# Recommender kernel: another order of the first two tiles and of the steady loop, with all weight chunks of tile 0 split

### What is the reference?

```python
B, M, N, D, C = (1024, 100, 5000, 256, 625)
b, n = (x.shape[0], W1.shape[1])
bipr = jnp.zeros((b, n + 1), jnp.float32)
bipr = bipr.at[jnp.arange(b)[:, None], x].set(1.0)
bipr = bipr[:, :-1]
h = bipr @ W1.T + b1
return h @ W2.T + b2
```

### Which lines change?

VectorE makes the four one-hot blocks of tile 0 in one go and cuts the digits of tile 1 after them; ScalarE widens the high digits of tile 0, VectorE all digits of tile 1. The second ids transfer is merged with the third. No chunk is left unsplit: tile 0 takes all 10 chunks from `w_parts`, and chunks 6 to 9 stand between the bursts of tile 1's counts. The warm-up falls from 20 to 14 matmuls. The one-hot blocks of later tiles are three instead of two (64, 32 and 32 rows). In the loop the counts of tile t+2 stand after 24, 31, 35 and 38 of the 40 matmuls instead of 11, 19, 28 and 35 (in the first pass after 26, 29, 34, 39 instead of 14, 22, 30, 36), the transpose stands after the first burst of counts, the second layer before the second, and ScalarE takes hT after the first burst's bits.

```diff
--- before.py
+++ after.py
@@ -21,20 +21,19 @@
 COUNT_STEPS = len(STEPS)
 BURSTS = COUNT_STEPS // COUNT_SLOTS
 FIRST_BLOCKS = [(0, 32), (32, 64), (64, 96), (96, 128)]
-BLOCKS = [(0, 64), (64, 128)]
-
+BLOCKS = [(0, 64), (64, 96), (96, 128)]
 
 
 CHUNKS = 10
 CHUNK_HI = HI // CHUNKS
-WHOLE_CHUNKS = [8, 9]
-
-FIRST_HI_BEFORE = [14, 22, 30, 36]
-HI_BEFORE = [11, 19, 28, 35]
-WARM_UP = 20
+
+
+FIRST_HI_BEFORE = [26, 29, 34, 39]
+HI_BEFORE = [24, 31, 35, 38]
+WARM_UP = 14
 KEEP_WARM = 8
 
-assert len(HI_BEFORE) == BURSTS and TILES % 2 == 0
+assert len(HI_BEFORE) == len(FIRST_HI_BEFORE) == BURSTS and TILES % 2 == 0
 assert CHUNK_HI * CHUNKS == HI and 11 * HI <= BANK
 
 
...
         y_ready = sem("y_ready")
         y_stored = [sem(f"y_stored{half}") for half in range(2)]
 
-        pieces = [(0, TILE), (TILE, 2 * TILE), (2 * TILE, BATCH)]
+        pieces = [(0, TILE), (TILE, BATCH)]
 
         def rows_of(t):
             return slice(t * TILE, (t + 1) * TILE)
@@ -127,22 +127,18 @@
         def chunk(c):
             return slice(c * CHUNK_HI, (c + 1) * CHUNK_HI)
 
-        def widen(copy, t):
-            for ints, to in ((lows_i, lows), (ids_i, highs)):
-                last = copy(to[:, rows_of(t), :], ints[:, rows_of(t)].unsqueeze(2).broadcast_to([IDS, TILE, 2]))
-            return last
+        def widen(copy, to, ints, t):
+
+            return copy(to[:, rows_of(t), :], ints.unsqueeze(2).broadcast_to([IDS, TILE, 2]))
 
         block = ctx.enter_context(nc.Block())
 
         @block.sync
         def _(sp):
             for c in range(CHUNKS):
-                if c < 2:
-                    lo, hi = pieces[c]
-                    sp.dma_start(ids_i[:, lo:hi], ids[:, lo:hi]).then_inc(ids_landed[c], 16)
-                if c == 4:
-                    lo, hi = pieces[2]
-                    sp.dma_start(ids_i[:, lo:hi], ids[:, lo:hi]).then_inc(ids_landed[2], 16)
+                if c in (0, 4):
+                    lo, hi = pieces[c // 4]
+                    sp.dma_start(ids_i[:, lo:hi], ids[:, lo:hi]).then_inc(ids_landed[c // 4], 16)
                 sp.dma_start(w1_s[:, chunk(c), :], w1[:, chunk(c), :]).then_inc(w_landed[c], 16)
             sp.dma_start(w2_s[:, :, :], w2).then_inc(small_landed, 16)
             sp.dma_start(b1_s[:, :], b1).then_inc(small_landed, 16)
@@ -172,41 +168,43 @@
 
             def split_low(c):
                 pool.wait_ge(w_high_ready, c + 1)
-                if c in WHOLE_CHUNKS:
-                    pool.wait_ge(w1_used, WHOLE_CHUNKS.index(c) + 1)
                 nc.gpsimd.tensor_tensor(w_parts[:, chunk(c), 1, :], w1_s[:, chunk(c), :],
                                         w_parts[:, chunk(c), 0, :].bitcast(f32), ALU.subtract)\
                     .then_inc(w_low_ready, 1)
 
 
-            pool.wait_ge(first_digits_ready, 1)
+            pool.wait_ge(lows_first, 1)
             for c in range(CHUNKS):
                 split_low(c)
 
         @block.vector
         def _(dve):
-            def cut(t):
+            def cut(t, wrap, x_new, low, high):
 
                 x = ids_i[:, rows_of(t)]
                 if t > 0:
                     dve.wait_ge(digits_int, t)
-                nc.vector.tensor_scalar(wrap_psum, x, 0.0, float(N_IDS + 1), ALU.is_lt, ALU.mult)\
-                    .then_inc(vec_chain, 1)
-                dve.wait_ge(vec_chain, 2 * t + 1)
-                nc.vector.tensor_tensor(id_psum, x, wrap_psum, ALU.add).then_inc(vec_chain, 1)
-                dve.wait_ge(vec_chain, 2 * t + 2)
-                nc.vector.tensor_scalar(lows_i[:, rows_of(t)], id_psum, LO - 1, None, ALU.bitwise_and)
-                nc.vector.tensor_scalar(x, id_psum, LO_BITS, None, ALU.arith_shift_right).then_inc(digits_int, 1)
+                nc.vector.tensor_scalar(wrap, x, 0.0, float(N_IDS + 1), ALU.is_lt, ALU.mult).then_inc(vec_chain, 1)
+                dve.wait_ge(vec_chain, 3 * t + 1)
+                nc.vector.tensor_tensor(x_new, x, wrap, ALU.add).then_inc(vec_chain, 1)
+                dve.wait_ge(vec_chain, 3 * t + 2)
+                nc.vector.tensor_scalar(low, x_new, LO - 1, None, ALU.bitwise_and).then_inc(vec_chain, 1)
+                nc.vector.tensor_scalar(high, x_new, LO_BITS, None, ALU.arith_shift_right).then_inc(digits_int, 1)
+
+            def cut_past_gpsimd(t):
+                cut(t, wrap_psum, id_psum, lows_i[:, rows_of(t)], ids_i[:, rows_of(t)])
 
             def one_hot(t, n):
                 lo, hi = blocks_of(t)[n]
                 if t > 0:
-                    if n == 0:
-                        dve.wait_ge(digits_ready, t)
+                    if n == 0 and t > 1:
+                        dve.wait_ge(digits_ready, t - 1)
 
                     dve.wait_ge(counted, (t - 1) * COUNT_STEPS + hi // 32 * COUNT_SLOTS)
                 rows = slice(t * TILE + lo, t * TILE + hi)
                 for digits, at, width in ((lows, 0, LO), (highs, LO, HI)):
+                    if t == 0 and n == 0 and digits is highs:
+                        dve.wait_ge(highs_first, 1)
                     last = nc.vector.tensor_tensor(
                         hot[:, lo:hi, at:at + width].rearrange("m b (v w) -> m b v w", w=2),
                         digits[:, rows, :].unsqueeze(2).broadcast_to([IDS, hi - lo, width // 2, 2]),
@@ -233,31 +231,41 @@
             nc.vector.tensor_copy(digit_bank[:, 0:LO // 2].bitcast(i32), digit[:, :].bitcast(i32))\
                 .then_inc(digit_in_psum, 1)
             dve.wait_ge(ids_landed[0], 16)
-            cut(0)
+
+            first_low, first_high = lows_i[:, rows_of(0)], ids_i[:, rows_of(0)]
+            cut(0, first_low.bitcast(f32), first_high, first_low, first_high)
             dve.wait_ge(digit_in_psum, 1)
-            dve.wait_ge(digits_int, 1)
-            widen(nc.vector.tensor_copy, 0).then_inc(first_digits_ready, 1)
-            dve.wait_ge(first_digits_ready, 1)
-            one_hot(0, 0)
-            one_hot(0, 1)
+            dve.wait_ge(vec_chain, 3)
+            widen(nc.vector.tensor_copy, lows, first_low, 0).then_inc(lows_first, 1)
+            dve.wait_ge(lows_first, 1)
+            for n in range(len(FIRST_BLOCKS)):
+                one_hot(0, n)
             dve.wait_ge(ids_landed[1], 16)
-            cut(1)
-            one_hot(0, 2)
-            one_hot(0, 3)
-            one_hot(1, 0)
-            dve.wait_ge(ids_landed[2], 16)
-            cut(2)
-            one_hot(1, 1)
+
+            cut(1, wrap_psum, id_psum, low_psum, id_psum)
+            dve.wait_ge(vec_chain, 6)
+            widen(nc.vector.tensor_copy, lows, low_psum, 1).then_inc(lows_first, 1)
+            dve.wait_ge(digits_int, 2)
+            widen(nc.vector.tensor_copy, highs, id_psum, 1).then_inc(highs_first, 1)
+            dve.wait_ge(lows_first, 2)
+            dve.wait_ge(highs_first, 2)
+            for n in range(len(BLOCKS)):
+                one_hot(1, n)
+            cut_past_gpsimd(2)
             dve.wait_ge(small_landed, 3 * 16)
             for t in range(TILES - 1):
 
+                if t == 0:
+                    add_halves(t)
                 if t + 2 < TILES:
                     one_hot(t + 2, 0)
-                add_halves(t)
+                if t > 0:
+                    add_halves(t)
                 if t + 3 < TILES:
-                    cut(t + 3)
+                    cut_past_gpsimd(t + 3)
                 if t + 2 < TILES:
                     one_hot(t + 2, 1)
+                    one_hot(t + 2, 2)
                     finish(t)
             add_halves(TILES - 1)
             finish(TILES - 2)
@@ -271,7 +279,10 @@
         def _(act):
             def widen_tile(t):
                 act.wait_ge(digits_int, t + 1)
-                widen(lambda to, ints: nc.scalar.activation(to, ints, ACT.Copy), t).then_inc(digits_ready, 1)
+                copy = lambda to, ints: nc.scalar.activation(to, ints, ACT.Copy)
+                if t > 0:
+                    widen(copy, lows, lows_i[:, rows_of(t)], t)
+                widen(copy, highs, ids_i[:, rows_of(t)], t).then_inc(highs_first if t == 0 else digits_ready, 1)
 
             def split_high(c):
                 act.wait_ge(w_landed[c], 16)
@@ -302,27 +313,36 @@
                                                 bias=b1_s[:, c:c + 1])
                 last.then_inc(hT_ready, 1)
 
+            def burst_to_bits(t, burst):
+                for step in range(burst * COUNT_SLOTS, (burst + 1) * COUNT_SLOTS):
+                    to_bits(t, step)
+
+            widen_tile(0)
             split_high(0)
+            burst_to_bits(0, 0)
+            split_high(1)
+            split_high(2)
+            burst_to_bits(0, 1)
+            split_high(3)
+            burst_to_bits(0, 2)
+            split_high(4)
+            burst_to_bits(0, 3)
+            for c in range(5, CHUNKS):
+                split_high(c)
             for burst in range(BURSTS):
-                for step in range(burst * COUNT_SLOTS, (burst + 1) * COUNT_SLOTS):
-                    to_bits(0, step)
```

(83 more changed lines are left out.)

### What did one profiled run look like?

One profiled execution on the slowest core, in us unless ns is written; L12 is line 12 of the kernel. 1 busy time (PEld: TensorE's weight loads), 2 busy tenths in 40 slices (PEclk: granted clock), 3 DMA queues, 4 the chain that ended last, 5 costly groups with the idle time before them and its releaser, 6 DMA issues.

```text
span 143.5 us, 3428 instructions
## 1 busy us (share of the span) xinstructions
PE 136.8 (95%) x1520; PEld 110.0 (77%) x1520; DVE 110.4 (77%) x88; ACT 66.8 (47%) x145; POOL 24.4 (17%) x17
## 2 busy tenths in 40 slices
PE   5999979999999999999999999999999999999991
PEld 5998868887877787687867886878688877888840
DVE  2999999999996999698979897989989882010022
ACT  3249799908261726253543455344615360621110
POOL 2157789996000000000000000000000000000000
PEclk9999999999999999999999999999999999999999
DMA  3999992000001000020002000200020001000004
GB/s 74 324 329 322 346 366 92 0 0 5 0 5 61 28 7 0 18 78 0 0 5 89 0 5 0 89 5 0 0 94 0 0 5 60 29 5 0 0 15 164
DMA packets 7352, 9.39 MB, mean 65 GB/s; under 512 B 638, under 2 KB 5958, under 8 KB 7338
## 3 DMA queue, kind: packets, MB, share of 16 engines
q1 hardware_dynamic: 7338, 9.18, 19.5%
HBM read 6.61 MB, written 2.56 MB: 64 GB/s over the span
## 4 chain that ended last, share of the span: by engine, by line
PE 83%; DVE 7%; issue 4%; ACT 2%; DMA 1%; DVEq 0%
PE acc L355 46%; PE counts L338 16%; PE fin L387 11%; PE acc L371 5%; DVE hot L210 5%; PE acc L366 2%; ACT bits L286 2%; DMA ids_i<-ids 1%; PE counts L387 1%; PE acc L382 1%; DVE y L267 0%; DVE digit_bank L196 0%; DVE lows_i L198 0%; DVE digit_bank L193 0%; DVE ids_i L199 0%
## 5 line engine op out<-in xcount | busy, mean ns | idle before, releaser
L210 DVE TENSOR_TENSOR hot<-lows,digit_bank 100x8192 bf16<-100x8192 bf16 (+1 forms) x18 | 70.9, 3938 | 0.0
L355 PE MATMUL acc<-w_parts,bits 128*128 128x512 f32 x280 | 70.5, 399 | 0.0
L286 ACT ACTIVATE bits<-counts 128x440 fp32r<-128x440 f32 (+1 forms) x96 | 44.4, 545 | 40.1 <-PE counts L338 40.1
L355 PEld LDWEIGHTS acc<-w_parts,bits 128*128 128x128 f32 x280 | 50.2, 188 | 10.2 <-ACT bits L286 0.4
L338 PEld LDWEIGHTS counts<-hot 100*128 100x128 bf16 x1024 | 29.1, 96 | 6.8 <-issue 5.5
L338 PE MATMUL counts<-hot 100*128 100x40 bf16 x1024 | 31.7, 180 | 0.8 <-DVE hot L210 0.4
L177 POOL TENSOR_TENSOR w_parts<-w_place,w_parts 128x1024 fp32r<-128x1024 f32 x10 | 23.6, 2379 | 9.2 <-ACT w_parts L278 9.2
L210 DVE TENSOR_TENSOR hot<-highs,digit_bank 100x2560 bf16<-100x2560 bf16 (+1 forms) x18 | 24.0, 1333 | 0.0
L387 PE MATMUL fin<-w_s,hT 128*128 128x512 f32 (+1 forms) x56 | 16.9, 441 | 0.0
L222 DVE TENSOR_TENSOR h<-acc,h_high 128x256 f32<-128x256 f32 x8 | 3.4, 423 | 17.3 <-ACT h_high L295 17.3
L344 PE MATMUL fin<-ident 128*128 128x128 f32 x88 | 13.2, 317 | 1.7 <-POOL ident L170 1.7
(11 more groups left out here) (21 smaller groups left out, 25.9 us busy)
## 6 DMA issues: line engine op xcount, KB each, us to landing
w_place<-w SPq DMA_DIRECT2D x10, 512.0 KB, 9.2
out<-y SPq DMA_DIRECT2D x7, 312.5 KB, 2.3
w_s<-w SPq DMA_DIRECT2D x1, 625.0 KB, 8.2
b_s<-b SPq DMA_DIRECT2D x1, 312.5 KB, 8.0
ids_i<-ids SPq DMA_DIRECT2D x1, 300.0 KB
out<-y SPq DMA_DIRECT2D x1, 256.0 KB, 2.0
ids_i<-ids SPq DMA_DIRECT2D x2, 50.0 KB
out<-y SPq DMA_DIRECT2D x1, 56.5 KB, 1.9
```

The costliest lines, as they stand in the source:

```text
L210: last = nc.vector.tensor_tensor(hot[:, lo:hi, at:at + width].rearrange("m b (v w) -> m b v w", w=2), digits[:, rows, :].unsqueeze(2).broa ...
L286: nc.scalar.activation(bits[:, t % 2, :, lo:hi], counts[:, step % COUNT_SLOTS, 0:(hi - lo) * HI].rearrange("p (b k) -> p k b", k=HI), ACT. ...
L355: last = nc.tensor.matmul(acc[:, half * BANK:(half + 1) * BANK], bits[:, half, k, :], w_parts[:, k].rearrange("p x d -> p (x d)"), start=( ...
```

### How long did it take before?

| what | value |
|---|---|
| median of 3 runs | 145.19 us (145.10 to 145.25) |
| the profiled execution's own time | 145.28 us |
| its span in the trace | 143.5 us |
| PE busy | 136.8 us, 95% of the span |
| DVE busy | 110.4 us, 77% |
| ACT busy | 66.8 us, 47% |
| POOL busy | 24.4 us, 17% |
| granted TensorE clock | 0.999 |
| share of PE in the chain that ended last | 83% |
| one tile's widening by ScalarE (L274, two copies, in the loop) | from 42.89 to 43.62 us |
| one pass of the loop, by the first transposes in the chain of two passes | 53.08 to 68.23 us |

### Did it help?

Run time went up by 1.0%.

The changed kernel takes 146.58 us (median of 4 runs, 146.26 to 147.12) against 145.15 us: a ratio of 1.0102 with a 95% interval of 1.0071 to 1.0132, so it is about 1% slower. The profiled execution took 146.64 us, its span is 144.9 us (143.5 before).

A forecast was written before the change was run, and what follows sets the result against it. The prediction took TensorE, 95% busy, to bound the kernel: 145.2 - 2.4 (head) + 4.4 (loop gaps), plus 0 to 1.0 (ScalarE's widening), is 147.2 to 148.2 us. It forecast 147.8 us, range 146.4 to 148.9.

The forecast's parts named there:

- TensorE is the bound: Whole kernel: TensorE is 95% busy, its matmuls without a gap from 34.89 us, so savings and gaps go straight into the time.
- gains of the head: Ahead of tile 1's first layer: counts begin about 1.3 us earlier, GpSimd ends near 31.4 instead of 34.46; 2.4 us gained.
- gaps of the loop: Before the next tile's first layer, TensorE waits for the last bits: about 0.7 us in five passes, 0.9 in the first, 4.4 together.
- The forecast of 32.5 us: End of the head: tile 1's first layer begins near 32.5 us instead of 34.89, behind chunk 9's four matmuls.
- TensorE's time saved on the unsplit chunks: In the head: the extra passes of the two unsplit chunks vanish inside the 2.4 us gained.
- ScalarE's widening: Between the loop's bursts: 0.73 us of widening may delay the last bits by up to 0.25 us in four passes, 1 us more.
- The forecast of a slower kernel: Whole kernel: 147.8 us predicted against 145.2; chance 0.89 slower, 0.03 within 0.2%.
- The strongest other side: In the loop: last bits come early enough or the gap is absorbed elsewhere, leaving the head's gain, 142.8 us; chance of faster 0.08.

### Why was the prediction right?

The main cause: the change puts the last burst of a tile's counts too close to the next tile's first layer. That layer needs all 12 steps of the bits (the 0/1 values that ScalarE makes of the counts, three steps a burst), and these are done 1.87 us after the burst begins (0.48 us until ScalarE starts, 1.39 for three steps). Before, the burst (0.83 us) and five matmuls (0.31 us for the first, 0.23 for each of the others) covered that. After, two matmuls do not: TensorE stands still for 0.55 us, and its first matmul behind the stop takes 0.1 us more. So each of five passes grew by 0.64 us (from 15.15 to 15.79), and in the first pass gap and restart are 0.9 us. With only the loop's counts moved back by three matmuls the pass was 15.13 us again and the changed kernel took 143.21 us instead of 146.58, and the old kernel with only its last burst moved from the 35th to the 38th matmul took 148.75 us instead of 145.21. So one distance explains the loss in both directions; the other moves in the loop (transpose, second layer, three one-hot blocks) were in the faster of these kernels too.

- The prediction said that TensorE is the bound, so that gains of the head and gaps of the loop go straight into the time. This held: -2.46 us in the head and +3.9 behind it (112.5 us from the start of tile 1's first layer to the end of the span, instead of 108.6) give +1.4; +1.43 us was measured.
- It said that the head (all that stands ahead of tile 1's first layer) gains 2.4 us, since the shorter warm-up lets the second of the ten weight chunks be split earlier and GpSimd, which makes the last part of each chunk, then works without a gap to about 31.4 us. Measured: GpSimd begins the second chunk at 10.20 us, ends the last at 31.35, and 2.46 us are gained. With the warm-up back at 20 matmuls everything on this chain moved by 0.65 to 0.71 us and the kernel took 147.94 us, so the chain is the right one in the changed kernel. But the prediction set the new end against GpSimd's old end (34.46 us), and that was not what held the old kernel: there TensorE itself was at work from 19.40 to 34.89 us with 0.4 us of waits, so the limit of the head passed from TensorE to GpSimd. The forecast of 32.5 us for tile 1's first layer did not need the old limit. Nor is the warm-up the whole gain: the longer one takes back only 0.65 of the 2.46 us in the traces, and which other moves of the head gave the rest was not run. TensorE's time saved on the unsplit chunks did not count by itself: it waits about 0.3 us for each of chunks 7, 8 and 9.
- It priced the gaps at 4.4 us (0.7 in five passes, 0.9 in the first). They measured 5 x 0.64 + 0.9 = 4.1 us, and the old first pass, with four matmuls behind its last burst, already lost about 0.2 us in the same way, so the net loss is 3.9 us. The mechanism is right, the size was 0.5 us too large: the rows gave 0.58 us between the end of the two matmuls and the last bits, which was raised to 0.7, and the old kernel's own small gap was overlooked (the prediction took its matmuls to follow one another without a gap from 34.89 us on).
- It added 0 to 1.0 us for ScalarE's widening between closer bursts. This term is the larger miss, if by little: 0.6 us of it stand in the forecast of 147.8, and it measured nothing on the path. The widening delays the third burst's bits by only about 0.05 us (they begin 0.53 instead of 0.48 us after the burst), and the last burst's bits begin 0.48 us after their burst, as before. The term counted the two copies as 0.73 us, from first start to last end, but the second starts 0.3 us after the first and the next step 0.3 us after that, so they take 0.6 us of ScalarE's time, and ScalarE still stands idle 0.17 us before the last burst's bits. (How 0.25 us a pass was worked out the prediction does not say.) The Trainium skill, "ScalarE: Activation LUTs", section "What ACT_TABLE_LOAD costs", says that back-to-back activations overlap by about 0.093 us; the copies here, of 0.42 us each, start 0.30 us apart, an overlap of 0.12, so the trace agrees in kind.
- These two make up nearly all of the 1.2 us by which the predicted 147.8 us lies above the 146.58 measured, which is inside the range of 146.4 to 148.9 near its low end. The forecast of a slower kernel was right.
- The strongest other side, that the gap is absorbed and only the head's gain is left (142.8 us), is near what the kernel gives once most of the gaps are closed: 142.90 us with the loop's counts three matmuls earlier and the last burst of the first pass after 35 matmuls too. That the two agree within 0.1 us is partly luck: in that trace the head gained 2.8 us (tile 1's first layer at 32.07), and the first pass still waits, now 0.52 us for VectorE's one-hot block.

### What carries over to other kernels?

Where one engine is saturated and its next stage needs the whole of another engine's output, count the work that is left between the last input and that stage, and compare it with the delay through the other engine: here 0.83 us for the burst and 0.54 for two matmuls against 1.87. A reordering can gain in one place (2.46 us) and lose more in a place that recurs (0.64 us in each of five passes), so check the recurring distance first. Moving one number back in the new kernel and forward in the old one tells such a cause from all that was changed along with it.

### What was not expected of the hardware?

The changed kernel spreads more than the old one: 146.26 to 147.12 us against 145.10 to 145.25. The traces show one source. The same 28 warm-up records take 5.75 us in the changed kernel, 5.33 with the loop's counts earlier and 5.17 with the first pass moved too:

```profile
1.72 5.75 PE L364 MATMUL fin<-ident 128*128 128x128 f32 x28 [1.72 <-POOL ident L166]
```

```profile
1.72 5.33 PE L364 MATMUL fin<-ident 128*128 128x128 f32 x28 [1.72 <-POOL ident L166]
```

```profile
1.72 5.17 PE L364 MATMUL fin<-ident 128*128 128x128 f32 x28 [1.72 <-POOL ident L166]
```

The records of a warm-up start 0.213 us apart at first and 0.112 us later, and the point between the two differs from run to run: the fast pace begins at 6.75, 5.88 and 5.50 us in these three traces, and between 5.45 and 6.73 in the other three. The column of the granted clock reads 1.00 (the 2.4 GHz level) even in the slow stretch, as the changed kernel's row from 1.70 to 3.70 us shows (busy time of PE, PEld, DVE, ACT, POOL, then the granted clock, the DMA share and GB/s):

```profile
1.70:3.70 2.00, 1.98 (x9) 1.98 (x10) 1.03 (x5) 0.43 (x2) 0.00 (x0) 1.00 0.68 153
```

The Trainium skill, "TensorE: Matmul & The Clock Gate", Part 1 (the clock gate), says that TensorE starts at half its clock and that the number of slow matmuls at the start varies from run to run of one kernel; the two paces, 1.9 to 1, and the three lengths here agree with it. The column of the granted clock does not speak against it: in each of the six traces the clock's record begins, at 1.00, only where the pace changes (6.71, 5.81 and 5.47 us in these three), and the column counts a stretch without a record as 1.00. In the changed kernel the first counts stand right behind the warm-up and GpSimd's chain behind them, so that difference reaches tile 1's first layer: it began at 32.43 us in the changed kernel and at 32.00 with the loop's counts earlier, 0.43 us, as the first counts did (7.31 and 6.88). In the chain of the old kernel VectorE's one-hot blocks stand at that place, not the warm-up. So they do with the shortest of the three warm-ups, where the first pass was moved too (the weight load of its first counts waits for the block), and the runs of that kernel spread only from 142.83 to 142.97 us:

```profile
6.97 0.88 PEld L358 LDWEIGHTS counts<-hot 100*128 100x128 bf16 x32 [0.28 <-DVE hot L208]
```

That the warm-up makes up the whole spread was not tried.
